# Linear attention's blocks overlapped by hand, and the delta rule's running sums placed one by one

## The diff under test

In `block_pass` the hardware loop over the blocks is written out, and three things move. The queries of block n+1 are made inside block n: two after its numerators, one before the first norm's mean, two between mean and variance, three after the variance. Their exponentials and rectified copies get three slots where there were two. The second and third norm of block n-1 (now with buffers of their own, `zt`, `yt`, and a `Norm` of their own, `tail`) run inside block n's feed forward; the last block's stay alone at the end. The inverse denominators are spread through four banks where there were eight. ScalarE loads its tables ahead at four places (`preload_act_table`).

In the delta rule, the running sum of the first chunk moves ahead of `fourth_power` and `norm_rows`, that of the second behind `y_scaled`; GpSimd waits for each sum by itself; and the reciprocal of the two rows of norms is taken row by row, with TensorE waiting for k's row and q's row separately.

```diff
-        q_exp, q_relu, q_elu = sb("q_exp", [P, 2, BLK]), sb("q_relu", [P, 2, BLK]), sb("q_elu", [P, HP, BLK])
+        SLOTS = 3
+        q_exp, q_relu, q_elu = sb("q_exp", [P, SLOTS, BLK]), sb("q_relu", [P, SLOTS, BLK]), sb("q_elu", [P, HP, BLK])
+        zt, yt = sb("l0_zt", [P, KD, BLK]), sb("l0_yt", [P, KD, BLK])
-        norm = Norm(nc, ctx, "l0_norm", ones)
+        norm, tail = Norm(nc, ctx, "l0_norm", ones), Norm(nc, ctx, "l0_tail", ones)
 # TensorE (one_block and last_norms of before are replaced)
+                        def first_queries(n):
+                            if n - first_n >= 3:
+                                pe.wait_ge(tail.std_ready, 2 * (n - 2) + START)
+                            query(n, 0, bank[5])
+                            pe.wait_ge(num_copied, HP * (n - 1) + HP - 1 + START)
+                            query(n, 1, bank[2])
+
+                        def attended(n):
                             pe.wait_ge(inv_ready, 2 * n + 2 + START)
                             pe.wait_ge(num_copied, HP * n + HP + START)
+                            if n < last_n:
+                                queries_taken(n + 1, 2)
...
+                        def first_norm(n):
+                            if n < last_n:
+                                query(n + 1, 2, bank[0])
+                            norm.tensor_mean(pe, z, z_ready, n + 1, mean_ps[:])
+                            if n < last_n:
+                                query(n + 1, 3, bank[1])
+                                query(n + 1, 4, bank[2])
+                            norm.tensor_var(pe, n, var_ps[:])
+                            if n < last_n:
+                                query(n + 1, 5, bank[3])
+                                query(n + 1, 6, bank[6])
+                                query(n + 1, 7, bank[7])
+
+                        def feed_forward(n):
                             pe.wait_ge(ln1_ready, 2 * n + 2 + START)
                             for m in range(KF):
+                                if m < 4 and n < last_n:
+                                    queries_taken(n + 1, m + 3)
                                 if m >= 4:
                                     pe.wait_ge(hidden_ready, KF * n + (m - 3) + START)
                                 for k in range(KD):
                                     mm = nc.tensor.matmul(h_ps[m % 4][:], w1[:, k, P * m:P * m + P], y[:, k], start=(k == 0), stop=(k == KD - 1))
                                 mm.then_inc(h_psum_ready, 1)
+                                if n > first_n and m == 0:
+                                    tail.tensor_mean(pe, zt, t_ready, 2 * n - 1, mean_ps[:])
+                                if n > first_n and m == 2:
+                                    tail.tensor_var(pe, 2 * n - 2, var_ps[:])
+                            if n > first_n:
+                                tail.tensor_mean(pe, zt, t_ready, 2 * n, mean_ps[:])
+                            if n < last_n:
+                                queries_taken(n + 1, HP)
                             for f in range(KF):
                                 pe.wait_ge(hidden_ready, KF * n + (f + 1) + START)
                                 for m in range(KD):
                                     mm = nc.tensor.matmul(acc[m][:], w2[:, f, P * m:P * m + P], hidden[:, f], start=(f == 0), stop=(f == KF - 1))
+                                if n > first_n and f == 1:
+                                    tail.tensor_var(pe, 2 * n - 1, var_ps[:])
                             mm.then_inc(w2_ready, 1)
 
-                        every_block(pe, one_block, last_norms)
+                        for hp in range(HP):
+                            query(first_n, hp, bank[hp])
+                        for n in range(first_n, last_n + 1):
+                            numerators(n)
+                            if n < last_n:
+                                first_queries(n + 1)
+                            attended(n)
+                            first_norm(n)
+                            feed_forward(n)
+                        for part in range(2):
+                            tail.tensor(pe, 2 * last_n + part, zt, t_ready, 2 * last_n + part + 1, mean_ps[:], var_ps[:])
 # ScalarE
+                        def one_block(n):
+                            for g in range(HP):
+                                act.wait_ge(num_ready, HP * n + g + 1 + START)
+                                nc.scalar.copy(o[:, g], num_ps[g % 2][:]).then_inc(num_copied, 1)
+                            if n < last_n:
+                                query(n + 1, 0, bank[5])
+                                query(n + 1, 1, bank[2])
+                                query(n + 1, 2, bank[0])
+                            norm.scalar_square(act, n)
+                            if n < last_n:
+                                query(n + 1, 3, bank[1])
+                                query(n + 1, 4, bank[2])
+                            nc.scalar.preload_act_table(ACT.Sqrt)
+                            norm.scalar_std(act, n, var_ps[:])
+                            if n < last_n:
+                                nc.scalar.preload_act_table(ACT.Exp)
+                                query(n + 1, 5, bank[3])
+                                query(n + 1, 6, bank[6])
+                                query(n + 1, 7, bank[7])
                             for m in range(KF):
                                 act.wait_ge(h_psum_ready, KF * n + (m + 1) + START)
                                 nc.scalar.activation(hidden[:, m], h_ps[m % 4][:], ACT.Gelu, bias=b1[:, m:m + 1]).then_inc(hidden_ready, 1)
-                        every_block(act, one_block, last_norms)
+                                if n > first_n and m == 1:
+                                    tail.scalar_square(act, 2 * n - 2)
+                                if n > first_n and m == 2:
+                                    nc.scalar.preload_act_table(ACT.Sqrt)
+                                    tail.scalar_std(act, 2 * n - 2, var_ps[:])
+                                    nc.scalar.preload_act_table(ACT.Gelu)
+                            if n > first_n:
+                                tail.scalar(act, 2 * n - 1, var_ps[:])
 # VectorE, end of one_block(n)
+                            norm.vector_centre(dve, n, z, mean_ps[:])
+                            if n < last_n:
+                                query(n + 1, 2)
+                                query(n + 1, 3)
+                            dve.wait_ge(t_ready, 2 * n - 1 + START if n > first_n else START)
+                            norm.vector_out(dve, n, norm.centre, y[:])
+                            dve.wait_ge(norm.done, n + 1 + START)
+                            affine(y, g1, be1, ln1_ready)
+                            if n < last_n:
+                                for hp in range(4, HP):
+                                    query(n + 1, hp)
+                            if n > first_n:
+                                last_norms(n - 1)
                             dve.wait_ge(ln1_ready, 2 * n + 2 + START)
-                            second_sum(n + 1)
+                            second_sum(n)
 # delta rule
                 def exponents(u, m, p, c):
-                    if c == 0:
-                        pool.wait_ge(s["n"], 2 * m + 2 + START)
+                    pool.wait_ge(s["n"], 2 * m + (c + 1) + START)
...
                 def norm_rows(m):
...
-                    dve.wait_ge(s["norm_inv"], 2 * m + 1 + START)
-                    nc.vector.reciprocal(rows[:, 0:2], rows[:, 0:2]).then_inc(s["norm_inv"], 1)
+                    dve.wait_ge(s["norm_inv"], 3 * m + 1 + START)
+                    for j in range(2):
+                        nc.vector.reciprocal(rows[:, j], rows[:, j]).then_inc(s["norm_inv"], 1)
...
                         late_factors(u, n, p, 1)
+                        decay_sum(m, 1 - p, 0)
                         fourth_power(u)
                         norm_rows(m)
                         new_state(u, n, 1)
-                        decay_sum(m, 1 - p)
                         scaled_k(m, 1 - p)
                         y_sums(u)
                         level_32_16(u, 1)
                         scaled_kb(m, 1 - p)
                         y_scaled(u)
+                        decay_sum(m, 1 - p, 1)
                         scaled_q(m, 1 - p)
```

More of the change, by code:

```diff
@@ L206, in linear_attention @@
         h_psum_ready, hidden_ready, w2_ready = sem("h_psum_ready"), sem("hidden_ready"), sem("w2_ready")
[L207 removed]
+        ln2_ready, t_ready = sem("ln2_ready"), sem("l0_t_ready")
         NT = T // P
@@ L243, in _ @@
                             nc.gpsimd.memset(norm.eps[:], 1e-5).then_inc(cleared, 1)
+                            nc.gpsimd.memset(tail.eps[:], 1e-5).then_inc(cleared, 1)
                             nc.gpsimd.memset(zeros[:], 0.0).then_inc(cleared, 1)
@@ L265, in _ @@
                             dve.wait_ge(first_in, 16 * 5 + START)
```

(131 more changed lines are left out.)

22 lines of the change are left out of this document (2 added, 20 removed).

## The computation

```python
def _L0_attn_ref(src, ...):                     # src: 2 x 2048 x 256, 16 heads of 64
    Q, K = elu(q) + 1.0, elu(k) + 1.0           # q, k, v = src @ Wq + bq, ...
    KV = einsum('bshd,bshm->bhdm', K, v)
    Z = 1.0 / (einsum('bshd,bhd->bsh', Q, K.sum(axis=1)) + EPS)
    o = einsum('bshd,bhdm,bsh->bshm', Q, KV, Z).reshape(b, s, H * DH)
    x = _layer_norm(src + o @ Wo + bo, g1, be1)             # first norm
    y = gelu(x @ W1 + b1) @ W2 + b2
    return _layer_norm(x + y, g2, be2)                      # second norm
x = _layernorm(x + _L0_attn_ref(x, ...))                    # third norm
x = _layernorm(x + _L0_ffn_ref(x, ...))                     # experts
x = _layernorm(x + _L1_attn_ref(x, ...))                    # delta rule
x = _layernorm(x + _L1_ffn_ref(x, ...))                     # channel mix
# delta rule, per token and head:
#   s = s * at;  u = kt @ s;  s = s + bt * kt (vt - u);  out = s @ qt
#   with q and k divided by their norms; the kernel works on chunks of 64 tokens
#   and needs the running sum of log(at) over each chunk
```

## The kernel as it stood

| what | value |
|---|---|
| time, median of 3 (lowest to highest) | 4628.68 us (4623.36 to 4631.74) |
| profiled execution: its own time / its span | 4636.23 us / 4634.4 us |
| PE busy over the span | 3983.1 us (86%) |
| DVE / ACT / POOL busy | 2334.3 us (50%) / 1919.1 us (41%) / 1425.7 us (31%) |
| block pass, 180 to 240 us: PE busy / granted clock | 44.32 of 60 us / 0.89 |
| block pass, 360 to 420 us: PE busy / granted clock | 47.44 of 60 us / 0.89 |
| kv pass, 60 to 120 us: PE busy / granted clock | 60.00 of 60 us / 1.00 |
| delta rule, 2000 to 3400 us: PE waits for scaled k (L1707 <- DVE d_qk L1455) | 28.2 us, 19 waits, longest 2.3 us |
| the same stretch: PE waits for scaled q (L1735 <- DVE d_qk L1467) | 5.9 us, 21 waits, longest 0.3 us |
| the same stretch: PE waits for the inverse norms (L1707 <- DVE d_rows L1449) | 4.0 us, 7 waits, longest 0.8 us |

### One profiled run, no edit

The page is one execution under the profiler, slowest core; times in us unless marked ns, Lnnn a source line. Parts: engine busy times, 40 slices in busy tenths (PEclk is TensorE's granted clock), DMA queues, the critical chain, the costliest instruction groups (busy, mean ns, idle before and its releaser), DMA issues. The chain is left out here.

```text
span 4634.4 us, 148225 instructions
## 1 busy us (share of the span) xinstructions
PE 3983.1 (86%) x66004; PEld 2675.4 (58%) x66005; DVE 2334.3 (50%) x3430; ACT 1919.1 (41%) x2823; POOL 1425.7 (31%) x1334
## 2 busy tenths in 40 slices
PE   8788888778689884699999999899998989979988
PEld 4333333323434552587887788788887878844433
DVE  4433344333231114466666766676676666634437
ACT  2222222222211111465665666566556656622223
POOL 0000000000030003456665566566666665600001
PEclk9888889988699997799999999999999999989999
DMA  3000000000410112100000000000000000010000
GB/s 120 4 0 0 0 13 6 0 0 0 174 36 15 37 35 92 51 11 10 7 11 11 11 7 11 11 7 11 11 11 8 11 10 10 8 66 20 26 0 37
DMA packets 76163, 105.13 MB, mean 23 GB/s; under 512 B 7408, under 2 KB 58416, under 8 KB 73264
## 3 DMA queue, kind: packets, MB, share of 16 engines
q1 hardware_dynamic: 65328, 73.54, 4.6%
q10 hardware_dynamic: 7168, 14.17, 0.8%
q0 software_dynamic: 3072, 8.39, 0.6%
HBM read 68.16 MB, written 27.92 MB: 21 GB/s over the span
## 5 line engine op out<-in xcount | busy, mean ns | idle before, releaser
L588 POOL MEMSET c_zeros<- 128x256 f32 x1 | 0.3, 311 | 1210.3 <-POOLq L51 1210.3
L1480 DVE TENSOR_TENSOR d_rhs_lv<-d_qk,d_ex 128x256 f32<-128x256 f32 x386 | 260.9, 729 | 0.0
L2070 PE MATMUL f_bank<-f_y,f_w 128*128 128x512 f32 x512 | 225.8, 598 | 15.4 <-DVE f_y L2115 15.4
L1707 PE MATMUL d_f<-d_rows,d_pick 64*128 64x128 f32 x1584 | 122.6, 295 | 67.7 <-DVE d_qk L1455 42.6
L2070 PEld LDWEIGHTS f_bank<-f_y,f_w 128*128 128x128 f32 x512 | 97.4, 191 | 142.1 <-issue 125.8
L1135 POOL TENSOR_TENSOR d_lhs_diag<-d_kb,d_ex 128x512 f32<-128x512 f32 x65 | 147.4, 2267 | 103.5 <-ACT d_exs L1272 98.8
L409 PE MATMUL l_bank<-y,w 128*128 128x512 f32 x256 | 129.6, 671 | 51.7 <-DVE y L451 51.7
L131 ACT ACTIVATE l_norm_square<-l_norm_centre 128x1024 f32<-128x1024 f32 x24 | 25.4, 1057 | 357.4 <-DVE l_norm_centre L144 357.4
L1509 DVE COPY_PREDICATED d_UQ<-d_level_masks,d_Z 128x256 f32<-128x256 uint32 x256 | 99.2, 437 | 140.6 <-issue 112.9
L1152 POOL TENSOR_TENSOR d_MMi<-d_MM,d_masks 128x512 f32<-128x512 f32 x64 | 81.6, 1275 | 240.4 <-ACT d_MM L1276 240.4
L1707 PEld LDWEIGHTS d_f<-d_rows,d_pick 64*128 64x128 f32 x1584 | 103.7, 197 | 83.1 <-issue 63.7
(11 more groups left out here) (358 smaller groups left out, 10537.1 us busy)
## 6 DMA issues: line engine op xcount, KB each, us to landing
sorted_in<-c_zeros SPq DMA_DIRECT2D x1, 5248.0 KB, 27.1
c_r_in<-sorted_in SPq DMA_DIRECT2D x40, 128.0 KB, 2.0
sorted_out<-c_r_y ACTq DMA_DIRECT2D x40, 128.0 KB, 1.7
c_gate<-in_expert_gate SPq DMA_DIRECT2D x9, 512.0 KB, 13.5
c_up<-in_expert_up SPq DMA_DIRECT2D x9, 512.0 KB, 14.3
c_down<-in_expert_down SPq DMA_DIRECT2D x9, 512.0 KB, 14.9
d_xb<-x SPq DMA_DIRECT2D x34, 128.0 KB, 3.0
d_x_res<-x SPq DMA_DIRECT2D x33, 128.0 KB, 2.5
```

Of the source, the lines that this page charges most:

```text
L1480: last = nc.vector.tensor_tensor(rhs_lv[:, l, :, j].rearrange("p h (m t) -> p h m t", t=half), blocks(qk2[p][:, c, :, j], half)[:, :, :, 1 ...
L1707: mm = nc.tensor.matmul(ps[:, P * hp:P * hp + P], pick[HALF[y], G4 * y + hp], rows[HALF[y], j], start=True, stop=True)
L2070: mm = nc.tensor.matmul(dst[m % 2][:], w[:, k, P * m:P * m + P], y2[:, k], start=(k == 0), stop=(k == KD - 1))
```

## A guess before measuring

The prediction took TensorE to bound the block pass, idle only while waiting for other engines. From 4629 us it took 120 (block passes) and 25 (delta rule), giving 4484, stated as 4490 us, range 4440 to 4545 us.

## Measured

Run time went down by 3.8%.

The changed kernel takes 4452.5 us (median of 4, 4443.86 to 4453.97) against 4629.36 us, a ratio of 0.9616 with a 95% interval of 0.9604 to 0.9628: 177 us less.

A forecast was written before the change was run, and what follows sets the result against it.

The forecast's parts named there:

- Holes in the block pass are the cost, and other blocks' work can fill them: Block passes: TensorE idles only waiting for other engines' small chains, 84 us a pass; filling them gives about 50 us.
- the hole before the denominators: Block pass, TensorE's wait for the inverse denominators: about 6.5 us a block, shrinking to some 2.5 us in three blocks.
- the one before the norm's output: Block pass, TensorE's wait for the first norm's output: about 6.5 us a block, shrinking to 2.7 us in three blocks.
- The square's and the third norm's holes: Block pass: the square's 2.5 us goes in three blocks, the third norm's 4 us from three feed forwards.
- Matmuls after a hole run slowly, and 10 us a pass of that are regained: Block pass: feed forward's first half took 15.97 us against 13.90 for the second; 10 us a pass regained.
- Two passes, 120 us: Linear attention: filled holes, about 50 us, and faster matmuls, 10 us, in each of two block passes; 120 us together.
- 25 us from the delta rule: Delta rule: moving VectorE's two sums regains 0.8 us of TensorE's wait for scaled k in each of 32 blocks.
- The way to slower: both moved sums delay what they now precede, and ScalarE's list and the tail norms' steps hold TensorE in the feed forward: Delta rule sums delay 2.3 us in 32 blocks; table loads, tail norms hold TensorE: about 4700 us; chance of slower 0.03.

## Looking back

### Why the prediction was right, and which term was too small

The forecast was 4490 us with 4440 to 4545 us around it; the kernel took 4452.5 us, inside the range and 37 us below the likeliest case. The main cause is that TensorE's holes, the stretches in which it waits for another engine, were filled with other blocks' work in the linear attention's block passes: they fell from 99.6 to 42.7 us in the first pass, and the matmuls behind them ran faster too. The terms, one by one:

- **Holes in the block pass are the cost, and other blocks' work can fill them.** Right. The linear attention's part alone took 4480 us against 4628, and the two block passes are 78.1 and 79.8 us shorter in the changed kernel's trace. Of the first, 56.9 us are holes; the forecast had 50 us. It had put the hole before the denominators at 2.5 us and the one before the norm's output at 2.7 us; they measured 1.6 and 2.2 us. The square's and the third norm's holes went in the three blocks, as forecast. The 7 us too few lie at the denominators, where 18.2 us went (25.9 to 7.7) and 12 were counted. The forecast spread 25.9 us evenly over four blocks, 6.5 us each, and took the whole gain for the queries' doing. The holes were 3.15 us in the first block and 7.58 us in the others, and with the queries put back to each block's start all were 3.1 us: of the 6.0 us that such a hole lost, 4.4 came from the tail norms, whose 3.35 us reciprocal and 1.23 us product had stood ahead of the denominators on VectorE. So the last block, which gets no queries, gained 4.4 us that the forecast hadn't counted.
- **Matmuls after a hole run slowly, and 10 us a pass of that are regained.** The mechanism was right, and this is the term that was mis-sized most: 21 us came back in the first pass (78.1 us minus 56.9 us of waits), twice what was counted. By the median of the run with the linear attention's part alone it is about 17 us a pass (147 us, less twice 56.9). The count leaned on one pair, the feed forward's two halves with 2.1 us between them. The row after the denominators, which the forecast didn't weigh, was worse: twelve records of the product with `wo` took 8.40 us, and take 5.42 us now. Filling the old kernel's holes with matmuls that nobody reads, with all waits kept, took it from 4628 to 4568 us, with the granted clock up from 0.88 to 0.99 in the pass; so 30 us a pass was there to be had from the clock alone.
- **Two passes, 120 us.** Measured 148 to 158 us in the traces and 147 us by the medians with this part alone. Writing the loop out, which comes with it, gave nothing (4632 us against 4628).
- **25 us from the delta rule.** Right in size: with this part alone the kernel took 4608 us against 4628, 20 us less with an interval of 13 to 26, and its delta rule was 24.0 us shorter in the trace. Also right was that one sum falls into VectorE's idle time. TensorE's wait for scaled k (28.2 us in 1400) vanished. But the other sum, which the forecast put "behind most of the work", held TensorE at scaled q: that wait rose from 5.9 to 20.0 us. With the sum moved behind scaled q the wait was 5.4 us and the kernel took 4437 us, 15 us less than the change. The forecast counted 0.8 of the 1.5 us a block at scaled k as regained and didn't say what takes the rest; the runs show that much of it went into the wait for scaled q, so the size came out partly by luck.
- **The way to slower: both moved sums delay what they now precede, and ScalarE's list and the tail norms' steps hold TensorE in the feed forward.** The delay at scaled q came, as just said, and cost less than the other sum gave. In the feed forward it didn't come: in the middle blocks no wait is left inside it, and mean and variance of the tail norms follow the products without a gap.

### What to carry to other kernels

A hole in TensorE's list can cost its length and then slow matmuls behind it: here 99.6 us of holes in a pass cost another 30 us. Price both, over all the rows that follow holes and not over one pair, before deciding what filling is worth. When work is moved off an engine's list, look at what stood behind it there: the third norm's reciprocal and product, once out of the way, were worth 4.4 us to the denominators' wait, and the queries that were put into it 1.6 us.

### What the runs showed of the hardware

The clock answered to TensorE's own activity and not to useful work: 92 added matmuls a pass, read by nobody, shortened a pass by 30.4 us. A short hole that stood alone cost little more than its length: after 2.24 us of waiting, behind long stretches of matmuls, four records of `w1` took 1.98 us in one block of the changed kernel, and 2.66 us in another. But the length of the hole doesn't settle it. In the old kernel with its holes filled, twelve records of `wo` behind holes of 0.71 and 0.93 us took 7.08 us in one block (granted clock 0.81 between 292 and 301 us) and 5.39 us in the next, behind holes of the same length; why is open. In the last block of the changed kernel's first pass, whose holes of 3.14, 1.50, 2.47 and 6.53 us follow one another, the granted clock was lower:

```profile
430.00:500.00 70.00, 55.65 (x124) 22.70 (x125) 29.48 (x25) 17.51 (x20) 0.00 (x0) 0.85 0.00 0
```

That is 0.85 in this stretch, against 0.99 between 300 and 420 us. Loading the square root's or the exponential's table took 1.28 us each time. The section "What ACT_TABLE_LOAD costs" of the page "ScalarE: Activation LUTs" in the Trainium skill gives about 1283 ns for the load; the trace agrees on that. It adds some 1380 ns to drain the engine; ScalarE's timeline in the changed kernel doesn't show that much, since the load starts at 217.78 us, as the activation before it (217.09 us, 0.68 us long) ends, and the next activation starts at 219.08 us:

```profile
217.09 0.68 ACT L465 ACTIVATE q_relu<-l_bank,l_columns 128x512 f32<-128x512 f32 x1
217.78 1.28 ACT L479 ACT_TABLE_LOAD   x1
219.08 0.69 ACT L136 ACTIVATE l_norm_std<-l_bank,l_norm_eps 128x512 f32<-128x512 f32 x1
```
